# The quadrant sums of V on GpSimd and VectorE, kept in unused slots

**Trace summary.** How to read it: one execution, slowest core, us unless ns; L and a number is a source line. 1 busy time by engine, 2 the same in 40 slices (tenths; PEclk the granted TensorE clock), 3 DMA queues, 4 the chain that set the end, 5 groups by cost and what they waited for, 6 DMA issues and landing times.

```text
span 389.7 us, 7950 instructions; the slowest of 8 cores (386.4 to 389.7 us)
## 1 busy us (share of the span) xinstructions
PE 371.4 (95%) x3078; PEld 267.8 (69%) x3078; DVE 333.1 (85%) x581; ACT 228.6 (59%) x321; POOL 212.0 (54%) x169
## 2 busy tenths in 40 slices
PE   8999897999999999999999999999999999889995
PEld 6666554556648846855874884686488457879995
DVE  2789999989898898989989889997989996986832
ACT  3699997576618536742761863575185569765500
POOL 3003317883915912950790492099959996797100
PEclk9999999899999999999999999999999999999999
DMA  8960103005311161081144106013230494000102
GB/s 202 325 206 21 54 2 108 2 4 159 108 56 56 64 209 53 3 209 62 56 117 154 56 22 181 13 42 98 65 110 2 113 311 135 3 3 2 63 22 82
DMA packets 11068, 34.57 MB, mean 89 GB/s; under 512 B 1086, under 2 KB 3774, under 8 KB 10518
## 3 DMA queue, kind: packets, MB, share of 16 engines
q1 hardware_dynamic: 11030, 34.05, 28.9%
HBM read 32.28 MB, written 1.57 MB: 87 GB/s over the span
## 4 chain that ended last, share of the span: by engine, by line
PE 55%; DVE 17%; issue 6%; ACT 2%; POOL 1%; DVEq 0%; ACTq 0%; POOLq 0%
PE bank L1698 24%; PE bank L1736 17%; PE bank L1915 8%; DVE main_arena L830 4%; PE bank L1725 3%; DVE main_arena L826 2%; DVE ch_max L885 2%; PE bank L1658 1%; DVE main_arena L658 1%; DVE yx_arena L765 1%; DVE main_arena L775 1%; DVE main_arena L656 1%; DVE mx L939 1%; POOL main_arena L485 1%; ACT main_arena L1369 1%
## 5 line engine op out<-in xcount | busy, mean ns | idle before, releaser
L1698 PE MATMUL bank<-vt_arena,main_arena 128*128 128x512 f16 x588 | 132.1, 379 | 0.0
L474 POOL TENSOR_TENSOR main_arena<-main_arena 128x512 f16<-128x512 f32 x53 | 68.7, 1319 | 96.5 <-ACT main_arena L1333 79.2
L1736 PE MATMUL bank<-yx_arena,main_arena 128*128 128x192 f16 x1152 | 99.8, 246 | 2.7 <-DVE main_arena L830 1.3
L1736 PEld LDWEIGHTS bank<-yx_arena,main_arena 128*128 128x128 f16 x1152 | 95.4, 98 | 5.6 <-DVE main_arena L830 2.4
L1698 PEld LDWEIGHTS bank<-vt_arena,main_arena 128*128 128x128 f16 x588 | 56.7, 98 | 62.0
L830 DVE TENSOR_TENSOR main_arena<-main_arena 128x1024 f16<-128x1024 f32 x47 | 69.6, 1483 | 3.6 <-ACT main_arena L1369 3.6
L826 DVE SCALAR_TENSOR_TENSOR main_arena<-ch_arena,ch_scale,bank 128x1024 f32<-128x1024 f32 x46 | 57.4, 1278 | 13.2 <-PE bank L1725 11.5
L1369 ACT ACTIVATE main_arena<-main_arena 128x1024 f16<-128x1024 f32 x48 | 50.4, 1053 | 26.4 <-DVE main_arena L826 25.4
L1317 ACT ACTIVATE main_arena<-main_arena 128x1024 f32<-128x1024 f32 x15 | 15.7, 1049 | 42.1 <-DVE main_arena L775 42.0
L1333 ACT ACTIVATE main_arena<-main_arena 128x512 f16<-128x512 f32 x51 | 29.5, 619 | 14.1 <-POOL main_arena L488 12.8
L1915 PE MATMUL bank<-vt_arena 128*128 128x192 f16 x384 | 33.3, 246 | 1.6 <-DVE vt_arena L354 1.3
(11 more groups left out here) (296 smaller groups left out, 562.9 us busy)
## 6 DMA issues: line engine op xcount, KB each, us to landing
ch_arena<-in_cheb SPq DMA_DIRECT2D x23, 512.0 KB, 4.9
main_arena<-in_vst SPq DMA_DIRECT2D x4, 1024.0 KB, 16.0
main_arena<-in_bs SPq DMA_DIRECT2D x8, 512.0 KB, 4.0
ch_arena<-in_wt SPq DMA_DIRECT2D x8, 512.0 KB, 4.8
main_arena<-in_wt SPq DMA_DIRECT2D x4, 1024.0 KB, 10.2
out<-ch_arena SPq DMA_DIRECT2D x8, 192.0 KB, 2.5
x<-in_x SPq DMA_DIRECT2D x2, 384.0 KB, 5.3
x<-in_x SPq DMA_DIRECT2D x1, 768.0 KB, 8.2
```

The costliest lines, as they stand in the source:

```text
L474: nc.gpsimd.tensor_tensor(sig[q % 2][:, SIG_AT[f], 1], src, sig[q % 2][:, SIG_AT[f], 0], ALU.subtract).then_inc(s["lo"], 1)
L1698: last = nc.tensor.matmul(p_l[:, b], sig[q % 2][:, SIG_AT[f], w, t * P:(t + 1) * P], vt[:, v, x, t], start=(start and t == 0 and w == 0 an ...
L1736: last = nc.tensor.matmul(p_d[:, i, 0:C], pkx[:, w, k, t], yx[:, i, t, m, k * C:(k + 1) * C], start=(t == 0 and k == 0 and w == 0 and m == 0),
```

**Timings so far.**

| what | value |
|---|---|
| time, median of 3 (lowest to highest) | 392.24 us (390.77 to 392.64) |
| the profiled execution: its time, its span | 391.47 us, 389.7 us |
| spans of the eight cores | 386.4 to 389.7 us |
| TensorE matmul busy | 371.4 us (95%) |
| VectorE busy | 333.1 us (85%) |
| ScalarE busy | 228.6 us (59%) |
| GpSimd busy | 212.0 us (54%) |
| chain that ended last | TensorE 55%, VectorE 17% |

**Reference program.**

```python
prod_s = jnp.einsum('bnt,btm->bnm', lhs_s, rhs_s)
S = jnp.einsum('nm,bmv->bnv', Vs, jax.nn.sigmoid(prod_s + bs))
S = jax.nn.softmax(S, axis=1)
rhs_c = jnp.einsum('kij,bij,bift->kbjft', cheb, S, x_tat)
```

**Modification.** The sums are formed from the unscaled quadrants, each in a slot of `vt` whose own content is split later: T2 in T1's slot, T1 in T3's, T3 in T4's; T4 stays in `vstage` over B21. B12's slot is now T2's. GpSimd forms T3, T2 and T4 (`v_sum`, six halves), VectorE forms T1 (`v_difference`, two halves). VectorE makes the low halves of T2 and T1 with the scale inside, GpSimd those of T3 and T4, for which ScalarE first scales in place and then rounds. ScalarE's two early scalings of B12 and B11 go. The orders of VectorE, ScalarE and the plain products change with it.

```diff
-        V_B12 = V_T4
-        V_SPLIT = ((V_B11, B11), (V_B21, B21), (V_B12, B12), (V_B22, B22), (V_T3, B22), (V_T1, B12), (V_T2, B11), (V_T4, B21))
+        V_B12 = V_T2
+        T2_AT, T1_AT, T3_AT = V_T1, V_T3, V_T4
+        V_SPLIT = ((V_B11, vstage[:, B11]), (V_B21, vstage[:, B21]), (V_B12, vstage[:, B12]), (V_B22, vstage[:, B22]),
+                   (V_T2, v_slot(T2_AT)), (V_T1, v_slot(T1_AT)), (V_T3, v_slot(T3_AT)), (V_T4, vstage[:, B21]))
+        B12_DONE = 4
+        LOW_BY_DVE = 12
...
+                def v_sum(dst, a_, b_, op):
+                    for h in range(2):
+                        part = slice(2 * h, 2 * h + 2)
+                        nc.gpsimd.tensor_tensor(dst[:, part], a_[:, part], b_[:, part], op).then_inc(s["vc"], 1)
...
+                for i in range(4):
+                    pool.wait_ge(s_v[i], 16)
                 pool.wait_ge(s["vl"], 2 * PLAIN)
                 low(0, A_S2, z[:, 1, 0])
                 low(0, A_S1, z[:, 1, 1])
-                for j in range(2 * PLAIN, 2 * len(V_SPLIT)):
+                v_sum(v_slot(T3_AT), vstage[:, B22], vstage[:, B12], ALU.subtract)
+                pool.wait_ge(s["vc"], 2)
+                v_sum(v_slot(T2_AT), v_slot(T3_AT), vstage[:, B11], ALU.add)
+                pool.wait_ge(s["vc"], 4)
+                v_sum(vstage[:, B21], vstage[:, B21], v_slot(T2_AT), ALU.subtract)
+                for j in range(LOW_BY_DVE, 2 * len(V_SPLIT)):
                     v_low_sum(j)
...
+                def v_difference(h):
+                    part = slice(2 * h, 2 * h + 2)
+                    nc.vector.tensor_tensor(v_slot(T1_AT)[:, part], vstage[:, B12, part], vstage[:, B11, part], ALU.subtract).then_inc(s["vt1"], 1)
...
                 y_low(5)
-                v_combine(0, 0, B22, B12, ALU.subtract, True)
-                y_low(6)
-                v_combine(0, 1, B22, B12, ALU.subtract, True)
-                v_combine(1, 0, B12, B11, ALU.subtract, False)
-                add_bs(1, 0, 0)
-                y_low(7)
-                ch_max(0, 2)
-                v_combine(1, 1, B12, B11, ALU.subtract, False)
-                y_low(8)
                 dve.wait_ge(s["mm"], 2)
                 row_max(0, BA, 0)
-                v_combine(2, 0, B11, B22, ALU.add, False)
+                y_low(6)
+                ch_max(0, 2)
+                v_difference(0)
+                y_low(7)
+                add_bs(1, 0, 0)
+                y_low(8)
+                v_difference(1)
                 y_low(9)
                 add_bs(1, 0, 1)
-                v_combine(2, 1, B11, B22, ALU.add, False)
-                dve.wait_ge(s["mm"], 4)
+                y_low(10)
+                v_low(8)
+                dve.wait_ge(s["mm"], 5)
                 row_max(0, BC, 2)
-                y_low(10)
-                v_combine(3, 0, B21, B11, ALU.subtract, True)
+                v_low(9)
                 y_low(11)
-                add_bs(1, 1, 0)
                 nc.vector.tensor_scalar(mx[:, 1:2], mx[:, 0:1], mx[:, 2:3], None, ALU.max).then_inc(s["c"], 1)
                 shift(0, 0)
-                v_combine(3, 1, B21, B11, ALU.subtract, True)
+                v_low(10)
+                add_bs(1, 1, 0)
                 y_low(12)
+                v_low(11)
...
-                dve.wait_ge(s["vls"], 2 * (len(V_SPLIT) - PLAIN))
+                dve.wait_ge(s["vc"], 6)
                 mask(0, 0)
...
                 mask(0, 2)
+                dve.wait_ge(s["vls"], 3)
                 low(0, 1)
...
+                    if f == V_T2 and j // 2 == PLAIN:
+                        act.wait_ge(s["vc"], 4)
+                        act.wait_ge(s["mm"], B12_DONE)
+                    elif j // 2 > PLAIN:
+                        act.wait_ge(s["vc"], 6)
+                        act.wait_ge(s["vt1"], 2)
+                        act.wait_ge(s["vl"], min(j - h - 1, LOW_BY_DVE - 1))
+                    part = src[:, 2 * h:2 * h + 2]
+                    if j >= LOW_BY_DVE:
+                        wait(act, s["vls"], j - h - LOW_BY_DVE - 1)
+                        nc.scalar.activation(part, part, ACT.Copy, scale=vsc[:, 0:1]).then_inc(s["vs"], 1)
+                        act.wait_ge(s["vs"], j + 1 - LOW_BY_DVE)
+                        nc.scalar.activation(vt[:, f, 0, 2 * h:2 * h + 2], part, ACT.Copy).then_inc(s["vh"], 1)
...
                 y_high(5)
-                v_scaled(0, B12)
                 y_high(6)
-                v_scaled(1, B11)
                 y_high(7)
+                y_high(8)
+                y_high(9)
+                y_high(10)
+                tanh(1, 0)
                 v_high(8)
-                y_high(8)
                 v_high(9)
+                y_high(11)
+                scale(1, 0)
                 v_high(10)
-                y_high(9)
+                y_high(12)
                 v_high(11)
-                y_high(10)
+                exp(0, 0)
+                factor(1, A_11, z[:, 0, 0])
+                y_high(13)
                 v_high(12)
-                tanh(1, 0)
-                y_high(11)
+                y_high(14)
                 v_high(13)
-                scale(1, 0)
-                y_high(12)
-                v_high(14)
-                exp(0, 0)
-                y_high(13)
-                v_high(15)
-                factor(1, A_11, z[:, 0, 0])
-                y_high(14)
+                y_high(15)
                 factor(1, A_12, z[:, 0, 1])
-                y_high(15)
                 tanh(1, 1)
                 scale(1, 1)
+                v_high(14)
                 high(0, 0)
                 high(0, 1)
+                v_high(15)
                 exp(1, 1)
...
-                        pe.wait_ge(s["vls"], 2 * (len(V_SPLIT) - PLAIN))
+                        pe.wait_ge(s["vl"], LOW_BY_DVE)
+                        if v in (V_T3, V_T4):
+                            pe.wait_ge(s["vls"], 2 if v == V_T3 else 4)
...
-                keep_busy(14, 6)
+                keep_busy(10, 6)
```

More of the change, by code:

```diff
@@ L112, in metaformer_program, with v_slot @@
         vstage = cut(main_a, 0, 8 * N).rearrange("p (q t n) -> p q t n", q=4, t=QT)
-        junk = vt_a[:, 6 * VQ_WORDS:6 * VQ_WORDS + HN].bitcast(f16)
-        junk_dve = vt_a[:, 6 * VQ_WORDS + HN:6 * VQ_WORDS + 2 * HN].bitcast(f16)
+        junk = vt_a[:, 4 * VQ_WORDS:4 * VQ_WORDS + HN].bitcast(f16)
+        junk_dve = vt_a[:, 4 * VQ_WORDS + HN:4 * VQ_WORDS + 2 * HN].bitcast(f16)
+        def v_slot(f):
+            return vt_a[:, f * VQ_WORDS:(f + 1) * VQ_WORDS].rearrange("p (t n) -> p t n", t=QT)
         xr = yx_a[0:HC, 0:G * N].rearrange("p (g n) -> p g n", g=G)
@@ L306, in metaformer_program @@
         names = ("const keep memset am usum sumA tr cp bn mv ut utc uq uas chain iw nmr qt qs dg rg rgs prodE zt tanhE sg tanh0 sig0 el emx eex erc etr erep er "
-                 "xn xth xtl klf klh kll kf kf1 kh klx lr lrh lrl y yh yl vsqa vsqv vsum vsc vh vh1 vl vls vs vc bs "
+                 "xn xth xtl klf klh kll kf kf1 kh klx lr lrh lrl y yh yl vsqa vsqv vsum vsc vh vh1 vl vls vs vc vt1 bs "
                  "prod z tanh sig comb hi lo mm t1 u cmax c nmax exp rden osc tr2 pk pkh pkl conv relu x2 chmax chsum chs "
@@ L322, in metaformer_program @@
         V_LOAD = (B11, B21, B12, B22)
-        V_B12 = V_T4
-        V_SPLIT = ((V_B11, B11), (V_B21, B21), (V_B12, B12), (V_B22, B22), (V_T3, B22), (V_T1, B12), (V_T2, B11), (V_T4, B21))
+        V_B12 = V_T2
+        T2_AT, T1_AT, T3_AT = V_T1, V_T3, V_T4
+        V_SPLIT = ((V_B11, vstage[:, B11]), (V_B21, vstage[:, B21]), (V_B12, vstage[:, B12]), (V_B22, vstage[:, B22]),
+                   (V_T2, v_slot(T2_AT)), (V_T1, v_slot(T1_AT)), (V_T3, v_slot(T3_AT)), (V_T4, vstage[:, B21]))
         PLAIN = 4
-        FIRST = ((A_11, V_B11, BA, True), (A_12, V_B21, BA, False), (A_11, V_B12, BC, True), (A_12, V_B22, BC, False),
-                 (A_S2, V_B12, BB, True), (A_S1, V_B22, BB, False), (A_S2, V_B11, BA, True), (A_S1, V_B21, BA, False))
+        FIRST = ((A_11, V_B11, BA, True), (A_12, V_B21, BA, False), (A_11, V_B12, BC, True), (A_S2, V_B12, BB, True),
+                 (A_12, V_B22, BC, False), (A_S1, V_B22, BB, False), (A_S2, V_B11, BA, True), (A_S1, V_B21, BA, False))
+        B12_DONE = 4
+        LOW_BY_DVE = 12
         V_BY_ACT = 6
@@ L465, in v_low_sum @@
                     pool.wait_ge(s["vh"], j)
-                    nc.gpsimd.tensor_tensor(vt[:, f, 1, 2 * h:2 * h + 2], vstage[:, src, 2 * h:2 * h + 2], vt[:, f, 0, 2 * h:2 * h + 2],
+                    pool.wait_ge(s["vl"], LOW_BY_DVE)
+                    wait(pool, s["vls"], j - h - LOW_BY_DVE)
+                    nc.gpsimd.tensor_tensor(vt[:, f, 1, 2 * h:2 * h + 2], src[:, 2 * h:2 * h + 2], vt[:, f, 0, 2 * h:2 * h + 2],
                                             ALU.subtract).then_inc(s["vls"], 1)
+                def v_sum(dst, a_, b_, op):
+                    for h in range(2):
+                        part = slice(2 * h, 2 * h + 2)
```

(20 more changed lines are left out.)

**Estimate beforehand.** No engine alone was taken to bound the kernel between 57 and 101 us; then TensorE's start counts. 3 us of TensorE idle, convolutions at most 1 us earlier and a third absorbed gave plus 2 us: 394.0 us, range 390.0 to 397.0.

**Outcome.** The kernel now needs 2.8% more time.

The changed kernel takes 402.64 us against 392.44 us (medians): slower by about 10.2 us. The ratio is 1.0283, 95% interval 1.0249 to 1.0318; it is not the quotient of these two medians, 1.026. The forecast was slower, but only by about 2 us.

A forecast was written before the change was run, and what follows sets the result against it.

The forecast's parts named there:

- Slower, through GpSimd's late low halves: Tile 1's second product waits for its factor's low half on GpSimd: 3 us of TensorE idle; slower given 0.45.
- the whole forecast loss: Whole kernel: plus 2 us, after perhaps a third of the delay at tile 1's second product is absorbed.
- The first convolutions would come at most 1 us earlier: Ahead of tile 1's products: VectorE's gain brings the first convolutions forward by at most 1 us.
- the forecast's best case: Last y at about 83 instead of 85.8 us, since TensorE itself has about 24 us of work from 58 us.
- GpSimd's sums would take 13 to 15.5 us: Six pieces on GpSimd after 60.0 us, at its low halves' 2.1 to 2.6 us, ending at 73 to 75.5 us.
- VectorE would win 6 to 7 us: Between 57 and 101 us: VectorE sheds 7.0 and 8.0 us of quadrant sums, gains about 8 us of new work.
- The last high half near 95 us, GpSimd's last low half near 97, the second product near 108: ScalarE's serial passes from 75 us, then GpSimd's last low half, then 10.9 us of lows and combinations before tile 1's second product.
- A third of the delay would be absorbed: After tile 1's second product, TensorE busy 233 of 238 us: perhaps a third of the delay absorbed, leaving plus 2 us.

**Why the forecast had the side right and the size wrong.**

**The main cause.** The change puts V's sums on one slow chain, and TensorE's own inputs stand behind that chain in the lists of ScalarE and VectorE. GpSimd forms three sums in six pieces from 59.3 to 76.2 us; ScalarE's rounding of T2 waits for the second sum (70.5 us) and that of T1 for the third. With those pieces cut to an eighth of their columns the kernel came from 402.6 to 397.4 us: 5.2 to 5.7 us, about half of the loss. Moving two factor low halves on GpSimd ahead of its late low halves of V gave a further 2.3 to 2.9 us (394.5), and leaving out ScalarE's four scale passes on top another 2.7 us (391.9 us, against 391.1 us for the kernel before in that comparison). Together that is the whole loss of 10.2 us within 1 us.

**Slower, through GpSimd's late low halves: right in mechanism.** The forecast was that tile 1's second product would wait for the low half of its factor on GpSimd. It did, 2.29 us against a forecast 3 us of idle. With the two factor lows moved forward alone the wait went and the kernel took 400.3 us, 2.4 us less than the changed kernel. So the side was right for the reason given, but this part alone is about the size of the whole forecast loss; the rest of the 10.2 us came by a way that the forecast put at nothing.

**The first convolutions would come at most 1 us earlier: this step failed.** They came 5.5 us later, 99.44 instead of 93.94 us. The forecast added up VectorE's time, ScalarE's list and GpSimd's list, and left out any wait of TensorE ahead of these convolutions: it missed that the bias addition, which frees the bank for TensorE's next product, now stands behind three low halves of T2 and T1 in VectorE's list, and these behind GpSimd's sums. TensorE stopped for 4.56 us at 75.7 us, in a place where it had no tie to V's sums. The granted clock then averaged 0.71 from 76.3 to 88 us, and 32 matmuls of the last y's took 6.35 us where 24 took 3.11 at the high level. So the last y ended at 87.99 us, not at 83, the forecast's best case, nor at the 85.75 of before.

The other 3.3 us of those 5.5 arose behind the last y. ScalarE's scaling and rounding of T3's second half stand ahead of the last y copy, 90.79 instead of 86.95 us, and those of T4's first half ahead of the rounding of the convolution's factors, 96.01 instead of 91.57 us. VectorE's low half of such a factor then took 2.30 instead of 1.22 us beside a low half on GpSimd. With the scale passes alone left out the first convolution came at 96.95 us. Moving the bias addition and two y lows forward in VectorE's list alone gave only 1.3 us (401.4): a 3.20 us wait came up at the last y, behind T1's low halves on VectorE, which stand behind a y copy that ScalarE's list has after T1's rounding. The Trainium skill, "PSUM — Partial Sum Buffer", section "Engine vs sequencer instructions", says that ScalarE's, VectorE's and GpSimd's queues are strict first-in-first-out. The trace agrees: in its place behind T2's and T1's low halves the bias addition ran at 79.47 us, and moved ahead of two of them at 74.22 us.

**GpSimd's sums would take 13 to 15.5 us: mis-sized.** They took 16.8 us in three pairs of 5.5 to 5.6 us, so they ended at 76.2 instead of 73 to 75.5 us. The forecast took the duration of GpSimd's low halves, 2.1 to 2.6 us a piece. Of each pair one piece took 2.35 us, and six of these would be 14.1 us; the other took 3.2 to 3.3 us, each begun while VectorE was in one of its new differences or low halves of V.

**VectorE would win 6 to 7 us: mis-sized, and held up by the sums.** Its two differences took 4.2 us and its four low halves 7.5 us (2.25, 2.65, 1.28 and 1.27), 11.7 in place of the forecast 8. Its busy time in the whole kernel fell by 1.9 us (333.1 to 331.2). The low half of 2.65 us took 1.28 us when GpSimd's sums were short, and in that run the last y ended at 81.84 us, ahead of the forecast 83: the gain was there where the sums did not hold it. The Trainium skill, "SBUF — State Buffer", section "Who interferes with whom", says that a VectorE instruction with two inputs in SBUF contends with a GpSimd instruction that reads SBUF (the on-chip memory); the 2.65 against 1.28 us agree.

**The last high half near 95 us, GpSimd's last low half near 97, the second product near 108: each 5 us early.** They came at 100.1, 102.3 and 112.97 us. The chain was the one that was forecast, begun later: ScalarE rounded the first half of T3 only at 85.52 us, after it had waited 3.04 us for the matmuls of a y that came late from TensorE's stop and low clock. Behind it, the two factor lows took 4.24 us, not 2.6, and the four combinations 5.3 us, not 7.0, so these two errors cancel.

**A third of the delay would be absorbed: wrong.** The fourth product of tile 1 starts 10.1 us late, and the kernel is 10.2 us slower. The 5 us in which TensorE of before is idle between 112 and 350 us (238 less 233) took up none of it.

**What stays open.** How much of the 5.2 us is the length of the sums and how much their hold on VectorE isn't parted: the run with short sums takes both away. Of TensorE's 4.56 us wait alone, which shrank by 4.05 us there, 1.7 us go with the later start of T2's low halves and 2.3 us with their greater length. The scale passes existed before as well (at 56 to 61 us); the run without them shows what they cost where they stand now, not what moving them back would give. The change also runs 10 instead of 14 filler matmuls ahead of the first convolution; its 24 matmuls took 3.61 instead of 2.15 us, but 2.15 us with the scale passes left out and the same 10, and no run put the four back. With the sums cut, the factor lows moved and the passes left out, tile 1's fourth product started 2.4 us ahead of before, and two waits of 1.30 and 0.53 us for VectorE took that lead away; so the three edits show what the chain cost, not that nothing else holds the kernel.

**What to carry to other kernels.**

When work moves to another engine, don't only add up busy time: for every new wait, look at what stands behind it in each engine's list, and above all whether an input of TensorE does. Three low halves of V that merely precede such an input in VectorE's list made TensorE wait 4.56 us here, although VectorE had less to do. And where a wait stands in two lists, mending one of them may only move it (1.3 us gained here instead of the 4.56 us that were waited).

**What the hardware showed beyond that.**

GpSimd and VectorE slowed each other here when both read two tensors from SBUF: VectorE's low half of 1.28 us took 2.25 and 2.65 us under GpSimd's sums, and GpSimd's factor low of 1.16 us took 2.12 us each at 102.3 us, under VectorE's low halves of the convolution's factors. The rows fit a wait for the other engine's whole instruction rather than a shared rate. GpSimd's piece from 70.60 to 72.96 us kept its 2.36 us, and VectorE's low half, begun at 71.79, ended 1.1 us behind it, at 74.04. GpSimd's next piece, begun at 72.91, then took 3.33 us, to 76.24, and VectorE's next low half, begun at 74.67, again ended 1.1 us behind it, at 77.32. A stop of 4.56 us also had a second price: the granted clock of TensorE was 1.00 from 59.3 to 76.2 us and averaged 0.71 from 76.3 to 88 us.
